# A plain layer norm and the weighted layer norm behind it, computed from one set of statistics

## What was changed

For each row tile of the attention's norm, the mean and variance of the plain norm are kept and the second set, of the normalised rows, is no longer taken. With variance v and e = 1e-5, the two norms together are (x - mean) times ((1 + e) v + e*e) to the power -1/2, which is the factor that GpSimd now computes.

- Batch 0 (under the cross part): the pass that writes the plain norm and the second statistics go; `b_scale` now reads `x_res` and runs at step 3 in place of 4.
- Batch 1 (under the attention of batch 0): the first ScalarE pass, the second statistics and both small shifts go. VectorE now computes (x - mean) * weight in units 10 to 13, ScalarE multiplies by the factor one unit later, GpSimd adds the bias in units 12 to 15. The multiplication by the weight on GpSimd goes.
- TensorE turns batch 1's tiles at units 22, 25, 28 and 31 (26, 29, 32 and 35 before), with `bank[7]` for tile 1, and starts keys and values at unit 35 (37 before).

```diff
-        NORM_BANKS = ((bank[7], bank[5], bank[7], bank[6]), (bank[2], bank[3], bank[4], bank[2]))
+        NORM_BANKS = ((bank[7], bank[7], bank[7], bank[6]), (bank[2], bank[3], bank[4], bank[2]))
...
-        ADD_AT, B_STAT_AT, B_SHIFT_AT, B2_STAT_AT, B2_SHIFT_AT = 0, 4, 11, 13, 19
+        ADD_AT, B_STAT_AT, B_SCALE_AT = 0, 4, 10
...
-        TURN_AT, TURN_EVERY = (26, 36), (3, 1)
+        TURN_AT, TURN_EVERY = (22, 36), (3, 1)
...
-        KV_AT = 37
+        KV_AT = 35
...
-            def b_weight(t):
-
-                pool.wait_ge(b_scaled, TB + t + 1)
-                nc.gpsimd.tensor_tensor(xn[:, t, :], xn[:, t, :], nw_row[:], ALU.mult).then_inc(b_weighted, 1)
-
...
+                    t = tile_at(u, B_SCALE_AT + 2, 1)
+                    if t is not None and b == 0:
+                        b_bias(t)
...
-                    t = tile_at(u, B_SHIFT_AT + 1, 1)
+                    t = tile_at(u, B_SCALE_AT + 1, 1)
                     if t is not None and b == 0:
-                        if t == 0:
-                            act.wait_ge(xn_turned["b"], TB)
-                        normalised("b", TB + t, xn[:, t, :], x_res[:, TB + t, :], b_plain)
-                    t = tile_at(u, (B2_SHIFT_AT, Y_SHIFT_AT)[b] + 1, 1)
-                    if t is not None and b == 0:
-                        normalised("b2", TB + t, xn[:, t, :], xn[:, t, :], b_scaled)
-                    elif t is not None:
+                        act.wait_ge(norm_rstd["b"], 2)
+                        act.wait_ge(b_scaled, TB + t + 1)
+                        nc.scalar.activation(xn[:, t, :], xn[:, t, :], ACT.Copy,
+                                             scale=rstd["b"][:, TB + t:TB + t + 1]).then_inc(b_weighted, 1)
...
-                V.tensor_scalar_add(var_eps[n][:, tiles], mv[n][:, tiles, 1], EPS).then_inc(norm_var[n], 1)
+                twice = n == "b"
+                V.tensor_scalar(var_eps[n][:, tiles], mv[n][:, tiles, 1], 1.0 + EPS if twice else 1.0, EPS * EPS if twice else EPS,
+                                ALU.mult, ALU.add).then_inc(norm_var[n], 1)
...
             def b_scale(t):
-                V.scalar_tensor_tensor(xn[:, t, :], xn[:, t, :], mv["b2"][:, t, 0:1], nw_row[:],
+                V.scalar_tensor_tensor(xn[:, t % TB, :], x_res[:, t, :], mv["b"][:, t, 0:1], nw_row[:],
                                        ALU.subtract, ALU.mult).then_inc(b_scaled, 1)
...
-                elif k == 2:
-                    dve.wait_ge(norm_rstd["b"], 1)
-                    for t in tiles:
-                        b_first(0, t)
                 elif k == 3:
-                    for t in tiles:
-                        b_second_stat(0, t)
-                    stat_end("b2", 0)
-                elif k == 4:
                     dve.wait_ge(small_loaded, 16 * 5)
                     for t in tiles:
                         b_scale(t)
...
-                if u == B_SHIFT_AT:
-                    shift_tiles("b", 1)
-                t = tile_at(u, B2_STAT_AT, 1)
+                t = tile_at(u, B_SCALE_AT, 1)
                 if t is not None:
-                    b_second_stat(1, t)
-                if u == B2_STAT_AT + TB:
-                    stat_end("b2", 1)
-                if u == B2_SHIFT_AT:
-                    shift_tiles("b2", 1)
+                    if t == 0:
+                        dve.wait_ge(xn_turned["b"], TB)
+                    b_scale(TB + t)
...
-                            if b == 0 and h == HEADS - 2:
-                                pe.wait_ge(xT_lo_done["b"], TB + 2)
...
-                        if (b, t) == (0, 1):
-                            pe.wait_ge(oT_lo_done, 2)
                         if (b, t) == (0, TB - 1):
                             pe.wait_ge(exp_done, UNITS - 2)
-                        if b == 0 and t >= 2:
-                            pe.wait_ge(xT_lo_done["b"], TB + t - 1)
+                        elif b == 0 and t >= 1:
+                            pe.wait_ge(xT_lo_done["b"], TB + t)
```

More of the change, by code:

```diff
@@ L106, in build @@
         rw = sb(top, "rw", [P, KD, 2, E], F32R)
-        NORMS = ("a", "b", "b2", "c", "y")
+        NORMS = ("a", "b", "c", "y")
         stats = {n: sb(top, f"stats_{n}", [P, NT, 6]) for n in NORMS}
@@ L112, in build @@
         rstd = {n: sb(top, f"rstd_{n}", [P, NT]) for n in NORMS}
-        shift = {n: sb(top, f"shift_{n}", [P, TB]) for n in ("b", "b2", "y")}
+        shift = {n: sb(top, f"shift_{n}", [P, TB]) for n in ("y",)}
         wo_sum, wo_mean = sb(top, "wo_sum", [P, KD]), sb(top, "wo_mean", [P, KD])
@@ L146, in build @@
         spare_row = sb(top, "spare_row", [P, 1])
-        to_next_256 = sb(top, "to_next_256", [P, 64])
+        to_next_256 = sb(top, "to_next_256", [P, 32])
         activated = sb(top, "activated", [P, 2, S])
@@ L233, in build @@
         norm_rstd = {n: sem(f"norm_{n}_rstd") for n in NORMS}
-        norm_shift = {n: sem(f"norm_{n}_shift") for n in ("b", "b2", "y")}
-        b_plain, b_scaled, b_weighted = sem("norm_b_plain"), sem("norm_b_scaled"), sem("norm_b_weighted")
+        norm_shift = {n: sem(f"norm_{n}_shift") for n in ("y",)}
+        b_scaled, b_weighted = sem("norm_b_scaled"), sem("norm_b_weighted")
         y_scaled, y_weighted, x_biased = sem("norm_y_scaled"), sem("norm_y_weighted"), sem("x_biased")
@@ L500, in _ @@
                     power("b", 0)
-                if k == 4:
-                    power("b2", 0)
                 if k >= 1:
@@ L506, in x_bias @@
             def x_bias(t):
-                pool.wait_ge(b_plain, t + 1)
+                pool.wait_ge(b_scaled, t + 1)
                 nc.gpsimd.tensor_tensor(x_res[:, t, :], x_res[:, t, :], ob_row[:], ALU.add).then_inc(x_biased, 1)
@@ L551, in _ @@
                     nc.gpsimd.tensor_tensor(p, p, row_inv[:, v:v + 1].broadcast_to([P, S]), ALU.mult).then_inc(prob_done, 1)
-                    for n, at in ((("b", B_STAT_AT + TB), ("b2", B2_STAT_AT + TB)),
-                                  (("y", 0), ("c", C_STAT_AT + 3 * TB - 2)))[b]:
+                    for n, at in ((("b", B_STAT_AT + TB),), (("y", 0), ("c", C_STAT_AT + 3 * TB - 2)))[b]:
                         if u == at:
                             power(n, 1 - b)
[L556 to L561, removed]
+                    t = tile_at(u, B_SCALE_AT + 2, 1)
+                    if t is not None and b == 0:
+                        b_bias(t)
+                    t = tile_at(u, Y_SHIFT_AT + 1, 3)
+                    if t is not None and b == 1:
+                        y_weight(t)
+                    t = tile_at(u, Y_SHIFT_AT + 2, 3)
+                    if t is not None and b == 1:
+                        y_add(t)
                     t = tile_at(u, X_BIAS_AT, 2)
@@ L812, in _ @@
                                              bias=neg_max[:, v:v + 1], accum_out=row_sum[:, v:v + 1]).then_inc(exp_done, 1)
-                    t = tile_at(u, B_SHIFT_AT + 1, 1)
+                    t = tile_at(u, B_SCALE_AT + 1, 1)
                     if t is not None and b == 0:
-                        if t == 0:
-                            act.wait_ge(xn_turned["b"], TB)
-                        normalised("b", TB + t, xn[:, t, :], x_res[:, TB + t, :], b_plain)
-                    t = tile_at(u, (B2_SHIFT_AT, Y_SHIFT_AT)[b] + 1, 1)
-                    if t is not None and b == 0:
-                        normalised("b2", TB + t, xn[:, t, :], xn[:, t, :], b_scaled)
-                    elif t is not None:
+                        act.wait_ge(norm_rstd["b"], 2)
+                        act.wait_ge(b_scaled, TB + t + 1)
+                        nc.scalar.activation(xn[:, t, :], xn[:, t, :], ACT.Copy,
+                                             scale=rstd["b"][:, TB + t:TB + t + 1]).then_inc(b_weighted, 1)
+                    t = tile_at(u, Y_SHIFT_AT + 1, 1)
+                    if t is not None and b == 1:
                         normalised("y", t, y_sb[:, t, :], y_sb[:, t, :], y_scaled)
@@ L966, in b_last @@
                 dve.wait_ge(b_scaled, t + 1)
-                V.scalar_tensor_tensor(xn[:, t, :], xn[:, t, :], rstd["b2"][:, t:t + 1], nb_row[:],
+                V.scalar_tensor_tensor(xn[:, t, :], xn[:, t, :], rstd["b"][:, t:t + 1], nb_row[:],
                                        ALU.mult, ALU.add).then_inc(xn_ready["b"], 1)
@@ L1053, in b_norm_part @@
                 elif k == 5:
-                    dve.wait_ge(norm_rstd["b2"], 1)
+                    dve.wait_ge(norm_rstd["b"], 1)
                     for t in tiles:
```

## What the kernel has to compute

```python
def _layernorm(x, axis=-1, eps=1e-05):
    m = jnp.mean(x, axis=axis, keepdims=True)
    v = jnp.var(x, axis=axis, keepdims=True)
    return (x - m) / jnp.sqrt(v + eps)

def layer_norm(x, w, b, eps=1e-05):
    mu = jnp.mean(x, axis=-1, keepdims=True)
    var = jnp.var(x, axis=-1, keepdims=True)
    return (x - mu) * jax.lax.rsqrt(var + eps) * w + b

def _L0_attn_ref(x, Wq, Wkv, Wo, norm_w, norm_b, out_norm_w, out_norm_b):
    xn = layer_norm(x, norm_w, norm_b)
    q = xn @ Wq                      # 8 heads of 64, one shared k and v
    ...
    return layer_norm(out @ Wo, out_norm_w, out_norm_b)

x = x + _L0_xattn_ref(_layernorm(x), ctx_1024, ctx_1024, ctx_1024)
x = x + _L0_attn_ref(_layernorm(x), L0_attn_Wq, L0_attn_Wkv, L0_attn_Wo, ...)
x = x + _L0_ffn_ref(_layernorm(x), L0_ffn_router_w, L0_ffn_w_gate, L0_ffn_w_up, L0_ffn_w_down)
```

## The kernel as it stood

| what | value |
|---|---|
| median of 3 runs | 1353.28 us (1353.04 to 1357.16) |
| profiled execution | 1354.21 us |
| its span | 1352.3 us |
| TensorE (PE) busy | 1315.2 us, 97% |
| VectorE (DVE) busy | 875.4 us, 65% |
| ScalarE (ACT) busy | 685.3 us, 51% |
| GpSimd (POOL) busy | 404.2 us, 30% |
| share of the chain that ended last | PE 88%, DVE 7%, ACT 2% |

### One profiled run, no edit

The page is one execution under the profiler, slowest core; times in us unless marked ns, Lnnn a source line. Parts: engine busy times, 40 slices in busy tenths (PEclk is TensorE's granted clock), DMA queues, the critical chain, the costliest instruction groups (busy, mean ns, idle before and its releaser), DMA issues.

```text
span 1352.3 us, 18208 instructions
## 1 busy us (share of the span) xinstructions
PE 1315.2 (97%) x6075; PEld 1081.3 (80%) x6075; DVE 875.4 (65%) x1194; ACT 685.3 (51%) x947; POOL 404.2 (30%) x344
## 2 busy tenths in 40 slices
PE   6999999999999999999999998999999999999997
PEld 5888888888878888888887776787888888888886
DVE  5644444444486444444445857867999999999994
ACT  3333333333334333333334856752878877877874
POOL 2222222222255222222222655736322222112211
PEclk9999999999999999999999999999999999999999
DMA  7222222222222222222210000323436841466300
GB/s 257 94 104 104 102 93 93 93 93 93 94 94 94 93 93 93 93 95 104 109 64 0 1 1 0 133 86 133 133 99 192 306 147 26 149 217 216 91 9 1
DMA packets 51066, 138.39 MB, mean 102 GB/s; under 512 B 5441, under 2 KB 5953, under 8 KB 51009
## 3 DMA queue, kind: packets, MB, share of 16 engines
q1 hardware_dynamic: 45776, 127.17, 26.0%
q0 software_dynamic: 5232, 10.50, 3.7%
HBM read 223.63 MB, written 10.22 MB: 173 GB/s over the span
## 4 chain that ended last, share of the span: by engine, by line
PE 88%; DVE 7%; ACT 2%; issue 2%; DMA 1%; POOLq 0%; SPq 0%; ACTq 0%; DVEq 0%
PE bank L1404 27%; PE bank L1406 27%; PE bank L1405 27%; PE bank L1412 4%; DVE activated L1178 1%; DVE probT_lo L1185 1%; ACT prob L811 1%; PE bank L1564 1%; DVE stats_b L926 1%; ACT probT_hi L805 1%; DVE gu_lo L1101 1%; DVE q_o L1118 1%; DVE xn L945 0%; PE bank L1565 0%; DMA x_res<-in_x 0%
## 5 line engine op out<-in xcount | busy, mean ns | idle before, releaser
L475 POOL TENSOR_TENSOR ctxN_lo<-ctxN_raw,ctxN_hi 128x512 fp32r<-128x512 f32 x128 | 165.8, 1296 | 504.7 <-DVE ctxN_hi L995 504.7
L1001 DVE TENSOR_TENSOR hid<-bank,activated 128x512 f32<-128x512 f32 x128 | 88.4, 691 | 277.0 <-ACT activated L688 277.0
L688 ACT ACTIVATE activated<-bank 128x512 f32<-128x512 f32 x128 | 76.6, 598 | 357.3 <-PE bank L1406 357.3
L1404 PE MATMUL bank<-xT_hi,ctxT_lo 128*128 128x512 f32 x512 | 200.9, 392 | 4.3 <-DVE ctxT_lo L988 4.3
L1404 PE MATMUL bank<-ctxN_hi,hidT_lo 128*128 128x512 f32 x512 | 199.4, 389 | 0.9 <-POOL ctxN_lo L475 0.9
L1405 PE MATMUL bank<-xT_lo,ctxT_hi 128*128 128x512 f32 x512 | 199.9, 390 | 0.0
L1406 PE MATMUL bank<-xT_hi,ctxT_hi 128*128 128x512 f32 x512 | 199.8, 390 | 0.0
L1406 PE MATMUL bank<-ctxN_hi,hidT_hi 128*128 128x512 f32 x512 | 199.2, 389 | 0.0
L1405 PE MATMUL bank<-ctxN_lo,hidT_hi 128*128 128x512 f32 x512 | 199.2, 389 | 0.0
L1101 DVE TENSOR_TENSOR gu_lo<-raw,gu_hi 128x2048 fp32r<-128x2048 f32 x69 | 156.4, 2292 | 10.2 <-ACT gu_hi L748 5.1
L1404 PE MATMUL bank<-gu_hi,xT_lo 128*128 128x512 f32 x376 | 149.0, 396 | 1.3 <-issue 0.5
(11 more groups left out here) (242 smaller groups left out, 2420.5 us busy)
## 6 DMA issues: line engine op xcount, KB each, us to landing
raw<-in_gate_up SPq DMA_DIRECT2D x69, 1024.0 KB
ctxT_raw<-in_ctx_turned SPq DMA_DIRECT2D x64, 512.0 KB, 3.8
ctxN_raw<-in_ctx_rows SPq DMA_DIRECT2D x64, 512.0 KB, 4.6
wo_raw<-in_gate_up SPq DMA_DIRECT2D x23, 1024.0 KB
xn<-in_down SPq DMA_DIRECT2D x23, 1024.0 KB
x_res<-in_down SPq DMA_DIRECT2D x23, 1024.0 KB
out_x<-x_res SPq DMA_DIRECT2D x8, 256.0 KB, 2.5
xn_rows<-xn SPq DMA_DIRECT2D x8, 256.0 KB, 2.4
```

The source lines that it names most:

```text
L475: nc.gpsimd.tensor_tensor(ctxN_lo[:, k % 2, :], ctxN_raw[:, (k // 2) % 2, k % 2, :], f32(ctxN_hi[:, k % 2, :]), ALU.subtract).then_inc(ctx ...
L688: nc.scalar.activation(activated[:, k % 2, :], X1[k % 2][:, :], ACT.Gelu_apprx_tanh).then_inc(gelu_done, 1)
L1001: V.tensor_tensor(hid[:, k % 2, :], X1[k % 2][:, :], activated[:, k % 2, :], ALU.mult).then_inc(hid_done, 1)
L1404: nc.tensor.matmul(out_ap, l_lo, r_hi, start=start and i == 0, stop=False)
```

## Timing with the edit

The kernel needs nearly the same time, 0.17% less.

The change took the median of 12 runs from 1354.95 us to 1353.45 us. The ratio over all runs is 0.9983 with a 95% interval of 0.9976 to 0.9991, which is 2.3 us of the time before (1.2 to 3.3); the two medians alone are 1.5 us apart. The gain is small but clear of the noise.

A forecast was written before the change was run, and what follows sets the result against it. TensorE, 97% busy, was taken to bound the kernel, so only its idle time near the norm could return. Terms: 1.0 - 1.0 + 0.7 + 1.3 = 2.0 us faster, 1351.2 us; range 1347.8 to 1354.4.

The forecast's parts named there:

- a gain of 1.0: Attention of batch 0: b_scale loses 1.0 us, ScalarE's saved passes give 0.7, the earlier last turn gives 1.3.
- the cross part gives back 1.0 us: Cross part: VectorE reaches b_scale less late, the stalling block stays; about half of 0.89 + 1.10 us returns.
- `b_scale`, behind GpSimd's multiply, takes 1.2 us in the attention: Batch 0's attention: two-SBUF-operand b_scale slowed by GpSimd as under the cross part, 4.79 / 4 = 1.2 us each.
- this loses about 1 us: Attention units 10 to 13: 4.8 us of b_scale replace 2.7 us of statistics plus about 1 us of small operations.
- The few small operations that the sum subtracted: VectorE in attention units 10 to 13: about 1 us of small operations saved, set against b_scale's 4.8 us.
- ScalarE's four passes saved in units 20 to 23 give 0.7 us: Attention units 20 to 23: four 0.81 us passes go where PE awaits exponentials; 0.7 of 2.7 us returns.
- the earlier last turn takes away 1.3 us of waiting for `xT_lo`: Attention: last turn at unit 31, four units ahead of keys and values instead of two, removes 1.3 us.
- The strongest way to lose: Units 12 to 15: bias passes hold VectorE to 1.8 us each, late exponentials stall unit 31's turn; 4 us lost, about 1357.5.

The follow-up runs named there:

- batch 0's part alone: The kernel before with only batch 0's norm as after the change; batch 1's norm, turns, keys and values as before: 1351.15 us, ratio 0.9964.
- batch 1's part alone: The whole change with batch 0's norm of before put back; batch 1's norm, turns, keys and values as after: 1355.75 us, ratio 0.9999.

## Afterwards

### Why the prediction was right in its total and wrong in its terms

The main cause of the measured outcome: merging batch 0's two norms freed VectorE in the first steps of batch 1's cross part, and TensorE's hole there closed, 4.4 us in the trace (31.60 to 27.20 us for the same work). With batch 0's norms merged and batch 1's norm left as before, the kernel was 4.9 us faster (3.3 to 6.5), where the whole change gave 2.3 us (1.2 to 3.3). The other half of the change, batch 1's norm under the attention of batch 0, gave 1.2 us of it back by the traces. Stretches at TensorE's lower clock took more in the profiled execution.

The prediction forecast 2.0 us faster, no difference above 0.3%, and this is what was measured. That the sum came out is luck: the cross part gave 3.4 us more than forecast (4.4 for 1.0), and the attention 2.2 us less (a loss of 1.2 for a gain of 1.0).

- **It said that the cross part gives back 1.0 us, half of two waits, since the four `b_scale` (one VectorE pass for each row tile) that stall TensorE stay and only move one step. This step failed.** All of it came back, and it was 4.4 us: there were three waits of TensorE for `ctxT_lo` (the low part of a context tile, which VectorE splits off) and one for `ctxN_lo`, 3.1 us in all, and the same work also kept TensorE busy 1.3 us longer. The block of four was not the stall by itself: it went from 4.79 to 3.79 us on VectorE, and TensorE waits for none of it. Before, norm work stood in each of five steps in a row, and VectorE took 27.61 us for four steps where TensorE's own work is 21.8 us (5.44 us a step); after, two of the steps have none, and VectorE took 22.78 us. So VectorE fell some 5.9 us behind before and 1.0 us after. That this lateness is what TensorE waited for is a reading of the two timelines; what was shown by running it is that batch 0's part brings the gain.
- **It said that `b_scale`, behind GpSimd's multiply, takes 1.2 us in the attention.** The size came true, 1.156 us, but its working did not: 1.2 us was the mean of the four under the cross part (4.79 / 4), and these were two of 1.76 and 1.78 us under GpSimd's work and two of 0.74 us without. What the traces show is that a `b_scale` begun under GpSimd's work ended 0.54 to 0.55 us behind it, so its length depends on when it begins. In the attention it began 0.42 us behind the start of a multiply of 1.04 us. The Trainium skill, page "SBUF — State Buffer", section "Who interferes with whom", states that a VectorE instruction with two inputs in SBUF contends with a GpSimd instruction that reads SBUF, and that one with at most one SBUF input, outside VectorE's two-port modes, does not; the trace agrees with both, as a statistics pass, with one SBUF input, took 0.68 us under the same multiplies.
- **It said that this loses about 1 us. The term was too small:** the units up to 18 (of the 32 into which batch 0's attention is cut) lost 2.2 us. VectorE's unit grew from about 1.9 us to 2.34 us (from one `b_scale` to the next), the row maximum came later behind it, and TensorE's waits for the exponentials in these units went from 1.0 us to 3.1 us. With the scale moved to one ScalarE pass, 1.8 us of the 2.2 came back and the kernel was 5.4 us faster than before (3.4 to 7.5). The few small operations that the sum subtracted did not shorten the units that TensorE waited in.
- **It said that ScalarE's four passes saved in units 20 to 23 give 0.7 us.** In the change this is not seen: units 18 to 31 became 0.9 us longer, as the turns (TensorE's transpositions of batch 1's tiles) were moved there. With the turns at their old units these units were 0.9 us shorter than before (25.87 against 26.76 us), so a saving of that size in these units is there, though no run takes ScalarE's passes away alone.
- **It said that the earlier last turn takes away 1.3 us of waiting for `xT_lo` (the low part of a turned tile). The wait went, but the gain did not follow.** The prediction left out what the turns wait for at their new places: the first waited for the query split that still held `bank[7]` (1.0 us), the second and third for the split of the tile before, since three tiles now share that bank (1.1 us). Running the change with the old turns gave 0.9980 (0.9968 to 0.9992) against 0.9983, and the same stage to 0.01 us in one trace of each: by the traces, moving the turns was worth nothing.
- **The strongest way to lose, GpSimd's bias passes that hold `b_scale` to 1.8 us, did not come up.** All four took 1.15 or 1.16 us. Only the last one met a bias pass, and it had begun first: there GpSimd's pass took 1.74 us, where the others took 1.28 to 1.29 us.

Not settled: the clock. In three of the six profiled executions (the whole change, the same with old turns, and batch 0's part alone) TensorE ran at 1.2 GHz for about 3 us behind its first waits of the attention, which cost 1.6 us. The kernel before, batch 1's part alone, and the change with the scale on ScalarE had no drop there. With one trace each it is open whether the closed hole has to do with it. By the traces the whole change is worth 4.4 - 1.2 = 3.2 us without such losses, which is still inside the measured interval. Of its twelve executions, the one with the highest mean granted clock (0.997) took 1350.67 us and the others (0.995 to 0.996) 1352.17 to 1354.95 us, so the clock's share in the 2.3 us is open. The times of the two parts, 4.9 us and 0.1 us less, also add up to more than the whole's 2.3 us; batch 1's loss of 1.2 us rests on traces, as the time of its part alone, 0.9999 (0.9989 to 1.0009), can't tell it from nothing.

### What to carry to other kernels

Read a stall of a full engine over several steps, not at the instruction that it waited for last: the engine that feeds it may be late from work of earlier steps, and then taking work away ahead can pay more than the wait shown. Before exchanging one VectorE pass for another, count its SBUF inputs and look at what GpSimd does at that moment; a pass with a second SBUF input in a step that GpSimd shares cost 1.16 us for 0.68 us here, and with that work on ScalarE and GpSimd 1.8 us of the loss came back. A wait that a new order removes is a gain only if the moved work does not wait at its new place.

### What was not expected of the hardware

Behind the four waits of the cross part the first matmul took 0.47 to 0.50 us in the records and the next started 0.31 to 0.34 us behind it, where in a run without waits matmuls take 0.39 us and start every 0.23 us. One of the four:

```profile
403.09 0.39 PE L1406 MATMUL bank<-ctxN_hi,hidT_hi 128*128 128x512 f32 x1
404.58 0.50 PE L1404 MATMUL bank<-xT_hi,ctxT_lo 128*128 128x512 f32 x1 [1.10 <-DVE ctxT_lo L988]
404.92 0.39 PE L1405 MATMUL bank<-xT_lo,ctxT_hi 128*128 128x512 f32 x1
```

So a wait costs more than its recorded idle time: about 0.1 us at the restart, and 0.16 us (0.39 - 0.23) ahead of it, in which the last matmul runs out with no other started behind it. Over the cross part's four waits 3.1 us of idle went with 4.4 us lost, and about 1.0 us of the other 1.3 us is explained by this.
